# Other places in the instruction order for all interleaved pieces of the first attention unit

## What was changed

All five tables of the first unit get other numbers. Some pieces thereby change their order among themselves as well. The operations, the semaphores they wait for, the prologue ahead of the first unit and the table of all other units are the same. Of the pieces named below, these are the places before and after (step, phase; for GpSimd pair of steps, place):

```diff
 PE_FIRST
-"T0.2": (0, 2), "T1.2": (0, 2), "N.1": (0, 2), "K0a.2": (1, 0), ... "V0a.2": (3, 0), "V0b.2": (3, 0), "M3.0": (4, 0),
-"M4.0": (5, 2), "K0a.3": (6, 2), "K0b.3": (6, 2), "K1a.3": (6, 2), "K1b.3": (7, 1), "M5.0": (7, 2),
-"V0a.3": (8, 0), "V0b.3": (8, 0), "V1a.3": (8, 0), "V1b.3": (8, 0), "Q0a.2": (9, 0), ... "K1b": (23, 0), "V0a": (26, 1)
+"N.1": (0, 2), "T0.2": (1, 0), "T1.2": (1, 1), "K0a.2": (1, 1), ... "V0a.2": (3, 1), "V0b.2": (3, 1), "M3.0": (4, 1),
+"M4.0": (6, 0), "K0a.3": (6, 2), "K0b.3": (7, 0), "K1a.3": (7, 0), "K1b.3": (7, 2), "M5.0": (8, 0),
+"V0a.3": (8, 2), "V0b.3": (8, 2), "V1a.3": (8, 2), "V1b.3": (8, 2), "Q0a.2": (8, 2), ... "K1b": (26, 2), "V0a": (28, 2)
 ACT_FIRST
-"sign3.0": (3, 1), "V0.2": (3, 1), "V1.2": (4, 0), "sign4.0": (4, 1), "Q0.2": (11, 1)
+"V0.2": (2, 1), "sign3.0": (4, 0), "V1.2": (4, 1), "sign4.0": (6, 0), "Q0.2": (9, 0)
 DVE_FIRST
-"M2.0": (1, 1), "M4.0": (6, 0), "xs01.4": (7, 0), "xs23.4": (8, 0), "M5.0": (8, 0), "x_agg.4": (8, 1)
+"M2.0": (1, 0), "M4.0": (6, 1), "xs01.4": (6, 1), "xs23.4": (7, 1), "M5.0": (7, 1), "x_agg.4": (7, 1)
 POOL_FIRST
-"low_K.2": (1, 1), "res.2": (2, 0), "low_K.3": (3, 2), "res.3": (4, 1), "x_pow.4": (5, 0), "low_Q.2": (5, 1)
+"res.2": (1, 0), "low_K.2": (1, 1), "low_K.3": (2, 2), "res.3": (2, 2), "x_pow.4": (3, 2), "low_Q.2": (5, 0)
 SP_FIRST (order)
-... "k.2", "hres.2", "x.4", "rows5.0", "cols6.0", "K.3", "rows6.0", "cols7.0", "k.3", "rows7.0", ...
+... "x.4", "cols5.0", "k.2", "rows5.0", "hres.2", "cols6.0", "rows6.0", "K.3", "cols7.0", "k.3", "rows7.0", ...
```

More of the change, by code:

```diff
@@ L85 @@
          "k0_2": 22, "xres": 22, "k0_3": 23, "rows6": 25, "cols7": 25, "rows7": 27, "y": 27, "vg0": 28, "cols0": 29}
-PE_FIRST = {"T0.2": (0, 2), "T1.2": (0, 2), "N.1": (0, 2), "K0a.2": (1, 0), "K0b.2": (1, 1), "K1a.2": (1, 1),
[9 rows of a table removed]
-ACT_FIRST = {"T0.2": (0, 0), "x_eps.3": (1, 0), "T1.2": (1, 0), "K0.2": (1, 1), "sign2.0": (1, 1), "h01.3": (2, 0),
[10 rows of a table removed]
-DVE_FIRST = {"N.1": (0, 0), "xs01.3": (0, 1), "xs23.3": (1, 0), "x_agg.3": (1, 0), "M2.0": (1, 1), "M3.0": (4, 0),
[4 rows of a table removed]
-POOL_FIRST = {"x_pow.3": (1, 0), "low_K.2": (1, 1), "res.2": (2, 0), "low_K.3": (3, 2), "res.3": (4, 1),
[4 rows of a table removed]
-SP_FIRST = {"cols3.0": 0, "rows3.0": 0, "cols4.0": 0, "K.2": 0, "rows4.0": 3, "cols5.0": 3, "k.2": 6, "hres.2": 6,
[5 rows of a table removed]
+PE_FIRST = {"N.1": (0, 2), "T0.2": (1, 0), "T1.2": (1, 1), "K0a.2": (1, 1), "K0b.2": (1, 1), "M2.0": (1, 2),
[9 rows of a table added]
+ACT_FIRST = {"T0.2": (1, 0), "x_eps.3": (1, 0), "T1.2": (1, 0), "sign2.0": (1, 1), "K0.2": (2, 0), "K1.2": (2, 0),
[8 rows of a table added]
+             "sign6": (26, 1), "high_K": (26, 1), "sq_K": (27, 1), "x_eps": (27, 1), "V0": (28, 1),
+             "sign7": (29, 1), "sq_Q": (30, 0), "V1": (31, 0), "h01": (31, 0), "h23": (31, 0)}
+DVE_FIRST = {"N.1": (0, 0), "xs01.3": (0, 1), "xs23.3": (0, 1), "x_agg.3": (1, 0), "M2.0": (1, 0), "M3.0": (4, 0),
[4 rows of a table added]
+POOL_FIRST = {"x_pow.3": (0, 2), "res.2": (1, 0), "low_K.2": (1, 1), "low_K.3": (2, 2), "res.3": (2, 2),
[4 rows of a table added]
+SP_FIRST = {"cols3.0": 2, "rows3.0": 4, "cols4.0": 8, "K.2": 12, "rows4.0": 14, "x.4": 15, "cols5.0": 15, "k.2": 20,
[5 rows of a table added]
 PE_START = ("M0.0", "T0.0", "T1.0", "K0.0", "K1.0", "Q0.0", "Q1.0", "V0.0", "V1.0", "bo", "T0.1", "T1.1", "K0.1", "K1.1",
```

## The program it belongs to

```python
h = jnp.maximum(_layernorm(x, axis=-1), 0.0)
allowed = (adj > 0) | (jnp.swapaxes(adj, 1, 2) > 0) | eye
q, k, v = jnp.split(h @ Wqkv.T + bqkv, 3, axis=-1)       # then split into 8 heads of 32
scores = jnp.einsum('bhqd,bhkd->bhqk', q * scale, k)
scores = jnp.where(allowed[:, None], scores, -jnp.inf)
ctx = jnp.einsum('bhqk,bhkd->bhqd', softmax(scores), v)
a = _layernorm(h + ctx @ Wo.T + bo, ln1_g, ln1_b)
ff = relu(a @ W1.T + b1) @ W2.T + b2
out = x + _layernorm(a + ff, ln2_g, ln2_b)
```

## Baseline

| | |
|---|---|
| median of three executions | 4100.52 us (4096.72 to 4103.6) |
| profiled execution | 4098.75 us |
| its span | 4097.0 us |
| TensorE busy | 3895.6 us (95%) |
| GpSimd busy | 3443.8 us (84%) |
| VectorE busy | 3291.3 us (80%) |
| ScalarE busy | 3074.8 us (75%) |
| mean granted TensorE clock, 110 to 120 us and 140 to 150 us | 0.96 and 0.75 |

### One profiled run, no edit

How to read it: one execution, slowest core, us unless ns; L and a number is a source line. 1 busy time by engine, 2 the same in 40 slices (tenths; PEclk the granted TensorE clock), 3 DMA queues, 4 the chain that set the end, 5 groups by cost and what they waited for, 6 DMA issues and landing times.

```text
span 4097.0 us, 62795 instructions
## 1 busy us (share of the span) xinstructions
PE 3895.6 (95%) x22148; PEld 1673.4 (41%) x22148; DVE 3291.3 (80%) x5620; ACT 3074.8 (75%) x5698; POOL 3443.8 (84%) x1737
## 2 busy tenths in 40 slices
PE   6799999999999999999999999999999999999996
PEld 3234444344444444444344444344444434333333
DVE  3578888888888888888888888888888888887873
ACT  5677777877777877777877777777777887676762
POOL 3589888889888888888889888888988889887785
PEclk9999999999999999999999999999999999999998
DMA  7644355343543446334454335544364433523200
GB/s 218 197 138 124 98 165 150 124 129 119 157 132 124 129 135 172 108 121 125 146 167 124 104 118 150 163 126 129 107 166 137 129 122 118 154 88 98 88 21 16
DMA packets 441947, 526.03 MB, mean 128 GB/s; under 512 B 22305, under 2 KB 352033, under 8 KB 441633
## 3 DMA queue, kind: packets, MB, share of 16 engines
q1 hardware_dynamic: 441632, 522.02, 42.8%
HBM read 404.50 MB, written 117.44 MB: 127 GB/s over the span
## 4 chain that ended last, share of the span: by engine, by line
PE 66%; DVE 15%; ACT 9%; issue 4%; DMA 2%; POOL 2%; SPq 1%; DVEq 0%; POOLq 0%; ACTq 0%
PE ctx_ps L837 20%; PE slot L807 15%; DVE probs L1214 12%; PE bank L877 10%; PE den_ps L820 8%; ACT slot L1119 6%; PE bank L773 4%; PE bank L868 3%; PE bank L781 2%; DVE mask L1195 2%; PE bank L851 2%; ACT cols_sign L989 1%; DMA adj_cols<-in_adj 1%; POOL pairs L1514 1%; PE bank L753 1%
## 5 line engine op out<-in xcount | busy, mean ns | idle before, releaser
L1214 DVE TENSOR_TENSOR probs<-slot,mask 128x512 f32<-128x512 f32 x4096 | 2568.7, 682 | 656.9 <-ACT slot L1119 620.7
L1514 POOL TENSOR_TENSOR pairs<-probs 128x1024 f32<-128x1024 f32 x1024 | 2418.3, 2377 | 448.4 <-DVE probs L1214 436.8
L1119 ACT ACTIVATE slot<-slot 128x512 f32<-128x512 f32 x4096 | 2156.7, 586 | 814.9 <-PE slot L807 808.6
L807 PE MATMUL slot<-q_stack,k_stack 128*128 128x512 f16 x4096 | 1230.4, 383 | 96.5 <-DVE probs L1214 88.3
L837 PE MATMUL ctx_ps<-probs,v_sb 128*32 128x512 f32 x8192 | 993.7, 603 | 0.0
L807 PEld LDWEIGHTS slot<-q_stack,k_stack 128*128 128x128 f16 x4096 | 356.4, 97 | 1115.3 <-DVE probs L1214 704.8
L868 PE MATMUL bank<-yT,w_sb 128*128 128x512 f32 x1024 | 510.1, 602 | 9.5 <-ACT yT L1068 1.2
L877 PE MATMUL bank<-w_sb,mlp 128*128 128x256 f32 x2048 | 495.3, 383 | 0.6 <-DVE mask L1195 0.4
L820 PE MATMUL den_ps<-pairs,ones 128*32 128x512 f32 x3584 | 463.0, 595 | 5.0 <-POOL pairs L1514 5.0
L877 PEld LDWEIGHTS bank<-w_sb,mlp 128*128 128x128 f32 x2048 | 382.0, 190 | 99.2 <-issue 26.5
L837 PEld LDWEIGHTS ctx_ps<-probs,v_sb 128*32 128x32 f32 x8192 | 217.1, 109 | 450.4 <-issue 351.9
(11 more groups left out here) (105 smaller groups left out, 2341.1 us busy)
## 6 DMA issues: line engine op xcount, KB each, us to landing
adj_cols<-in_adj SPq DMA_DIRECT2D x256, 512.0 KB, 3.6
adj_rows<-in_adj SPq DMA_DIRECT2D x256, 512.0 KB, 4.7
qk_dram<-mlp SPq DMA_DIRECT2D x64, 512.0 KB, 4.3
q_stack<-qk_dram SPq DMA_DIRECT2D x256, 128.0 KB, 4.2
k_stack<-qk_dram SPq DMA_DIRECT2D x56, 512.0 KB, 7.7
yT<-in_x SPq DMA_DIRECT2D x33, 512.0 KB, 3.9
qk_dram<-mlp SPq DMA_DIRECT2D x64, 256.0 KB, 2.5
y<-h_dram SPq DMA_DIRECT2D x32, 512.0 KB, 5.4
```

What stands on the lines that cost most here:

```text
L807: pe.matmul(slots[half][:, e, :], k_stack[:, h, kt * P:(kt + 1) * P], q_stack[:, h, :], start=True, stop=True).then_inc(scored, 1)
L1119: act.activation(slots[half][:, e, :], slots[half][:, e, :], ACT.Exp, scale=EXP_SCALE) \
L1214: dve.tensor_tensor(probs[:, s % PR, j, :], slots[half][:, e, :], mask[:, at, :], ALU.mult) \
L1514: gp.tensor_tensor(pairs[:, m % 2, heads], probs[:, a, heads], probs[:, a + 1, heads], ALU.add) \
```

## Forecast, written ahead of the run

TensorE was taken to bound the steady part, with engines waiting for each other in the first unit; 9.5 us from three waits, plus 3 us elsewhere, less 3 us for blocks, gave 4091 us, range 4079 to 4107 us.

## Timing with the edit

Run time stayed within half a per cent, down by 0.26%.

| | before | after |
|---|---|---|
| median | 4102.26 us (4096.3 to 4107.09, 10 runs) | 4089.53 us (4084.65 to 4096.79, 10 runs) |
| ratio | | 0.9974, 95% interval 0.9965 to 0.9983 |
| profiled execution, its span | 4098.75 us, 4097.0 us | 4087.57 us, 4085.7 us |
| TensorE busy | 3895.6 us | 3893.3 us |
| VectorE, ScalarE, GpSimd busy | 3291.3, 3074.8, 3443.8 us | 3292.5, 3074.0, 3442.6 us |

A forecast was written before the change was run, and what follows sets the result against it.

The forecast's parts named there:

- Slack only in the first unit, and passed on in full: First unit: only some 30 us of slack from 120 to 250 us, and what precedes it, can move; gains reach the end.
- Three gaps at steps 6 to 10 would give 9.5 us: First unit: shorter waits at chunk 3's key matmuls (2 us), value matmuls (4 us) and GpSimd's hole (3.5 us).
- the wait of 6.33 us: VectorE's wait at step 8: chunk 3's value matmuls, moved behind both halves' scores, should hold it back some 4 us less.
- VectorE waited for an exponential: Chunk 3's key projection, one lump of 4.54 us: spread over three places, VectorE's 4.10 us wait should cost 2 us less.
- GpSimd's 7.92 us: GpSimd's idle time, to be filled by putting the residual sum and the power ahead of the next sums; 3.5 us saved.
- 3 us for all other places: Rest of the first unit: about 3 us gained at places that could not be costed singly.
- 3 us off for new blocks: First unit: 3 us lost as ScalarE drains chunk 2's values before TensorE made them and mask piece 2 comes sooner.
- The way to a slower end: Those blocks and chunk 3's key store each stop all engines 3 to 5 us; near 4110 us; slower by over 0.2%: 0.24.

## Looking back

### Why the prediction was right, and which steps of it were wrong

The prediction said 4091 us, 9.5 us less than before; measured are 4089.53 us, 12.7 us less. Its frame held, but the terms of its sum did not. That the sum came out 3.2 us from the measured gain is luck: 9.5 us were put on places that gave nothing, 3 us were taken off for a cost that did not show, and 3 us stood for what gave nearly all.

**The main cause.** The new kernel starts its second unit 11.2 us earlier. About 7 of these 11 us come from the second half of the first unit, and most of these from TensorE no longer standing before a PSUM bank that a mask piece still holds. In the old order the transposes of mask piece 3 came just ahead of the first key matmul of the next projection and took its bank (a mask piece takes the bank whose turn is next and does not pass the turn on); TensorE idled for 3.86 us at that matmul, with the next scores behind it, and ScalarE and VectorE ran dry. Moving only that piece behind the key matmuls, and only VectorE's mask piece 5 half a step ahead, shortened the old kernel's first unit by 6.5 us from step 20 on (4098.08 against 4103.24 us in time); putting both back in the new kernel lengthened it by 6.1 us and brought the wait back with 4.71 us (4095.36 us in time, ratio 0.9983 to the old kernel, where the whole change has 0.9974). The other 4 us come from the new places of the pieces left over from the prologue (the rest of the first unit's own mask, chunks 2 and 3, the statistics of chunk 4), and they are there by step 6: from the first multiplication to step 6 the old kernel takes 36.42 us and the new one 32.74 us. On what queues allow, the page "PSUM — Partial Sum Buffer" of the Trainium skill, section "Engine vs sequencer instructions", says that ScalarE's, VectorE's and GpSimd's queues are strictly first in, first out, and that TensorE's matmuls start in program order. The traces agree: the scores of step 21's second half stood behind the key matmul and its 3.86 us. The Trainium skill's page "Perfetto Trace Analysis", section "Matmuls", advises that independent groups of matmuls rotate through different banks, so that emptying one overlaps the next group. This kernel alternates between two, but its mask pieces share the next piece's bank, and there the trace shows the overlap only where the next user stands behind the time at which the bank is emptied.

**Slack only in the first unit, and passed on in full: right.** In the steady part TensorE is busy for 128 of 130 us in both traces. The lead of 11.2 us at the start of the second unit is still 11.2 us fifteen steps later, and 11.2 us in the last steps of the attention (4003.65 against 4014.87 us). For all seven changed kernels the difference of the medians lies within 2.5 us of the shift at the start of the second unit.

**Three gaps at steps 6 to 10 would give 9.5 us: wrong.** This is the step that failed. With only the key and value matmuls of chunk 3 at their new places the kernel took 4102.08 us (ratio 1.0003); with only GpSimd's three pieces at theirs, 4099.86 us (ratio 1.0). And with all new places in force, the stretch from step 6 to step 16 took 64.30 us, against 64.09 us before, although the wait of 6.33 us shrank to 2.37 us there: TensorE waited elsewhere instead, for 2.09 us ahead of the transposes of mask piece 4 and for 2.14 us ahead of the denominators, whose sums came late from GpSimd. Each gap was the symptom of a wait elsewhere. VectorE waited for an exponential because ScalarE waited for TensorE, and TensorE for a bank held by a mask piece; spreading the matmuls did not end that first wait (3.22 us remained ahead of the value matmuls). GpSimd's 7.92 us were slack: filled, they came back as 10.43 us ahead of a piece whose input was late. The two groups together, and the value matmuls together with VectorE's mask piece half a step earlier, were not run.

**3 us for all other places: this term was mis-sized.** It was meant to hold what could not be costed singly, and it was nearly the whole gain, 11.2 us in the first unit. The rows for it were to be had: in the trace of before TensorE's longest wait in the unit is 5.77 us, ahead of the first key matmuls of chunk 2 (2.25 us in the new kernel), and TensorE's waits for banks released by a mask piece sum to 21 us in the first unit's time, with 3.86 and 2.28 us at the two places above. In the new kernel they still sum to 15.6 us, and its longest wait of all is such a one: mask piece 0 stands just ahead of the first transposes of chunk 4, and TensorE waits 4.80 us there (2.75 us in before).

```profile
143.85 1.11 PE L766 MATMUL bank<-ident,xh 128*128 128x128 f32 x4 [4.80 <-DVE mask L1195]
```

The prediction costed the longest gaps on the engines that were starved, and not the engine that starved them.

**3 us off for new blocks (the values of chunk 2 emptied early, mask piece 2 earlier): not seen.** Up to step 6, where these pieces stand, the new kernel gains 3.7 us; the old code itself took 0.9 us longer there in another trace. If the blocks cost anything, the other new places gave more.

**The way to a slower end** expected blocks of 3 to 5 us each to bring the time to 4110 us. One part of it was right: the filled gaps were slack. GpSimd did wait 18.74 us in one piece and TensorE then 2.14 us for its sums, but the stretch from step 6 to step 16 grew by only 0.2 us.

**What stays open.** The 4 us of the pieces left over from the prologue are shown as a sum (their new places alone moved the start of the second unit by 3.9 us, with a time of 4100.80 against 4103.24 us, at the edge of the noise), not by piece. The wait of 5.77 us that shrank to 2.25 us is read from the traces as the likeliest source; no run changed it alone. In the second half the two mask pieces account for 6.1 to 6.5 of about 7 us; what the other new places there give or cost is not told apart.

### What to carry to other kernels

When in-order engines starve each other, follow each idle gap back to the one wait that nothing else explains, and cost that: here it was TensorE before a bank, 3.86 us, with 4.49 and 3.21 us of echoes on ScalarE and VectorE behind it. Where pieces share two banks, a piece whose emptying depends on a slow third party (a load, another engine's place in its program) should be issued behind the pieces that would need its bank, not ahead of them. Here, filling an idle hole of GpSimd only moved the hole.

### What the runs showed of the hardware

In two places a wait of TensorE cost more than its length, as the granted clock was low behind it. The clock has two levels, 2.4 GHz (1.00 in the rows) and 1.2 GHz, and a stretch with a fraction has both. The two key matmuls behind the wait of 3.86 us took 2.07 us, and such a pair takes 1.02 us at the full clock (the line below); from step 26 to step 27 of the old kernel 33 matmuls were busy for 6.31 us at a clock of 0.80, around a wait of 2.28 us, and with mask piece 5 moved ahead 32 of them were busy for 4.25 us at 1.00. The page "TensorE: Matmul & The Clock Gate" of the Trainium skill, Part 1, says that throttled is the default and that activity releases it. The rows of before here agree: the clock is 0.50 while TensorE stands idle and in the matmuls just behind, and 1.00 from 186 us on.

```profile
180.00:181.50 1.50, 0.00 (x0) 0.00 (x0) 1.50 (x4) 0.81 (x1) 1.50 (x1) 0.50 0.00 0
182.75:184.60 1.85, 1.85 (x2) 0.65 (x3) 0.00 (x0) 0.00 (x0) 0.00 (x0) 0.50 0.44 75
186.00:188.00 2.00, 2.00 (x18) 0.45 (x20) 1.85 (x4) 1.32 (x2) 0.60 (x1) 1.00 0.97 323
```

```profile
193.13 1.02 PE L773 MATMUL bank<-mlp,wqkv_sb 128*128 128x512 f32 x2
```

Between traces of identical code the time from step 6 to step 7 differs by 1.7 us (the old kernel, and the one with two moved mask pieces), and from step 7 to step 20 the offset of these two stays within 0.1 us. Over the whole span it does not: the kernel with only the left-over pieces at new places began its second unit 3.9 us early and had a profiled span 3.4 us longer (4100.4 against 4097.0 us), with the same code in all later units. What delayed those stays open.
